# Turning pixels through three PSUM banks, another order of the token products, and table steps placed among the attention

### What is the reference?

```python
tokens = patchify(shifted_concat(x), 16)              # (32, 16, 3840): five shifts of three channels
h = layernorm(tokens) * gamma + beta                  # over the 3840
h = h @ W_tok + b_tok                                 # (32, 16, 192)
h = concatenate([h, txt], axis=1)                     # (32, 48, 192): 16 image and 32 text tokens
h = h + attention(layernorm(h))                       # 12 heads of 16
h = h + ffn(layernorm(h))                             # 8-bit codes; the activation is a table of 64 entries

def ffn(a):
    acc1 = clip(round(a / 0.02), -128, 127) @ W1.T + b1          # 768 hidden
    g = gelu_lut[clip(round(acc1 * M1) - 10, -128, 127) + 128]
    return ((g + 120) @ W2.T) * (0.01 * 0.01) + b2
```

### Which lines change?

The pixels' turning uses three banks instead of two, and a bias row is issued in parts between single turns instead of whole after each tile's three. The token products take VectorE's six chunks first and wait for GpSimd's three only ahead of those. Parts 1 to 4 of the table become six parts, one in each of six rounds of attention, between the keys and the row sums. Two runs of filler products are shortened, from 16 to 13 and from 4 to 2.

```diff
@@ -92,6 +92,10 @@
 Y_BANKS = (0, 1, 3, 7, 0, 1)
 B_QT = 2
 HID_BANKS = (4, 5, 6, 0, 1)
+
+XT_BANKS = (0, 1, 4)
+BIAS_AFTER = {2: ((0, 0, 9),), 3: ((1, 0, 3),), 4: ((1, 3, 6),), 5: ((1, 6, 9),), 6: ((2, 0, 4),), 7: ((2, 4, 9),),
+              8: ((3, 0, 4),), 9: ((3, 4, 9),), 10: ((4, 0, 4),), 11: ((4, 4, 9),)}
 OUT_BANKS = (3, 7)
 
 
@@ -672,7 +676,7 @@
                 for c0 in range(0, NCH, 3):
                     j = 3 * t + c0 // 3
                     act.wait_ge(xt_ps, j + 1)
-                    a.copy(xt[:, t, c0:c0 + 3, :], ps[0:KC, j % 2, 0:3 * P].rearrange("p (c k) -> p c k", c=3)).then_inc(xt_act, 1)
+                    a.copy(xt[:, t, c0:c0 + 3, :], ps[0:KC, XT_BANKS[j % 3], 0:3 * P].rearrange("p (c k) -> p c k", c=3)).then_inc(xt_act, 1)
 
             centre(0)
             centre(1)
@@ -964,22 +968,24 @@
                     then(v.tensor_scalar(thr[:, :], thr[:, :], MAGIC - LUT_SHIFT, None, ALU.subtract))
                     then(v.tensor_tensor(thr[:, :], thr[:, :], kf[:, :], ALU.is_lt))
                     then(v.tensor_tensor(thr[:, :], thr[:, :], th0[:, :], ALU.add))
+                if part == 2:
                     then(v.tensor_scalar(nz[:, :], df[:, :], 0.0, None, ALU.not_equal))
                     then(v.tensor_reduce(lcol[:, 0:1], nz[:, :], AX.X, ALU.add))
-                if part == 2:
+                if part == 3:
                     then(v.tensor_tensor(nz[:, :], nz[:, :], thr[:, :], ALU.mult))
                     then(v.tensor_reduce(lcol[:, 1:2], nz[:, :], AX.X, ALU.add))
                     then(v.tensor_copy(steps_i[:, :], lcol[:, 0:1]))
-                if part == 3:
+                if part == 4:
                     then(v.tensor_scalar(tfast[:, :], b1f[:, :], -1.0, lcol[:, 1:2], ALU.mult, ALU.add))
                     v.tensor_scalar(afast[:, :], tfast[:, :], -1.0, 0.5, ALU.mult, ALU.add)
                     v.tensor_tensor(tall[:, :, :], thr[:, :].unsqueeze(1).broadcast_to([P, FC, LUT]),
                                     b1f[:, :].unsqueeze(2).broadcast_to([P, FC, LUT]), ALU.subtract)
-                if part == 4:
-
+
+                if part == 5:
                     then(v.tensor_scalar(lcol[:, 3:4], lcol[:, 0:1], 1.5, None, ALU.is_gt))
                     v.tensor_scalar(lcol[:, 4:5], lcol[:, 2:3], -1.0, 1.0, ALU.mult, ALU.add)
                     then(v.tensor_scalar(lcol[:, 5:6], lcol[:, 3:4], -0.5, 0.5, ALU.mult, ALU.add))
+                if part == 6:
                     v.tensor_tensor(lcol[:, 6:7], lcol[:, 4:5], lcol[:, 3:4], ALU.mult)
                     then(v.tensor_tensor(lcol[:, 7:8], lcol[:, 5:6], lcol[:, 2:3], ALU.mult))
                     v.tensor_scalar(sfin[:, :], lcol[:, 6:7], lcol[:, 2:3], S_OUT, ALU.add, ALU.mult)
@@ -997,13 +1003,12 @@
                 dve.wait_ge(h_ready, hi)
                 layernorm_stats(tiles, then)
                 v.tensor_scalar(var1[:, lo:hi], mv[:, lo:hi, 1], EPS, None, ALU.add).then_inc(lnv_ready, 1)
-                steps_of_table(n)
+                if n == 0:
+                    steps_of_table(0)
                 dve.wait_ge(lns_ready, n + 1)
                 for t in tiles:
                     normalize(t)
 
-            steps_of_table(3)
-            steps_of_table(4)
             dve.wait_ge(dmask_ready, 6)
 
             def own_keys(i):
@@ -1053,6 +1058,9 @@
                     row_max(i + buf, buf)
                 if exists(i + 2):
                     own_keys(i + 2)
+
+                if 0 < i <= 12:
+                    steps_of_table(i // 2)
                 if not exists(i + 2):
                     shift_last()
                 row_sum(i, 0)
@@ -1203,36 +1211,37 @@
                           gbw[:, :, :, :, :].rearrange("p k s x c -> p (k s) x c")[:, :, xm:WIN:NXM, :],
                           start=(xm == 0), stop=(xm == NXM - 1))
             last.then_inc(gbp_ps, 1)
-            keep_clock(16, 0)
-
-            def turn_windows(t):
+            keep_clock(13, 0)
+
+            def turn_windows(j):
+
+                t, c0 = j // 3, j % 3 * 3
                 pe.wait_ge(centred[t], 3)
-                for c0 in range(0, NCH, 3):
-                    j = 3 * t + c0 // 3
-                    if j >= 2:
-                        pe.wait_ge(xt_act, j - 1)
-                    for k in range(3):
-                        last = tr(ps[0:KC, j % 2, k * P:(k + 1) * P], xc[:, t, (c0 + k) * KC:(c0 + k + 1) * KC], ident[:, :])
-                    last.then_inc(xt_ps, 1)
-
-            def bias_row(n, s):
-
-
+                if j >= 3:
+                    pe.wait_ge(xt_act, j - 2)
+                for k in range(3):
+                    last = tr(ps[0:KC, XT_BANKS[j % 3], k * P:(k + 1) * P], xc[:, t, (c0 + k) * KC:(c0 + k + 1) * KC], ident[:, :])
+                last.then_inc(xt_ps, 1)
+
+            def bias_row(n, first, end):
+
+                s = ORDER[n]
                 pe.wait_ge(w_in[s], 16 * 6)
-                for ch in range(NCH):
+                for ch in range(first, end):
                     j = (n * NCH + ch) % 4
                     last = mm(ps[32 * j:32 * j + 32, 3, 0:E], gbp[:, 1, s, ch:ch + 1].broadcast_to([KC, 32]), wa[:, s, ch],
                               start=(n == 0 and ch < 4), stop=(n == NS - 1 and ch >= NCH - 4),
                               tile_position=(0, 32 * j), skip_group_check=True)
-                if n == NS - 1:
+                if n == NS - 1 and end == NCH:
                     last.then_inc(bpart_ps, 1)
 
             pe.wait_ge(consts_ready, 1)
             pe.wait_ge(gbp_ready, 1)
-            for n in range(TT):
-                turn_windows(n)
-                bias_row(n, ORDER[n])
-            bias_row(NS - 1, ORDER[NS - 1])
+            for j in range(3 * TT):
+                turn_windows(j)
+                for part in BIAS_AFTER.get(j, ()):
+                    bias_row(*part)
+
             def turn_weights(u):
 
                 if u >= 2:
@@ -1247,12 +1256,14 @@
                 last.then_inc(wt_ps, 1)
 
             def tokens(t):
-                for ch in range(NCH):
-                    last = mm(ps[:, 4 + t, 0:E], xt[:, t, ch], we[:, ch], start=(ch == 0), stop=(ch == NCH - 1))
+
+                for ch in (*range(CP, NCH), *range(CP)):
+                    if t == 0 and ch == 0:
+                        pe.wait_ge(folded, NS)
+                    last = mm(ps[:, 4 + t, 0:E], xt[:, t, ch], we[:, ch], start=(ch == CP), stop=(ch == CP - 1))
                 last.then_inc(tok_ps, 1)
 
             pe.wait_ge(xt_act, TT * 3)
-            pe.wait_ge(folded, NS)
             pe.wait_ge(we_ready, NCH - CP)
             turned = 0
             for t in range(TT):
@@ -1268,7 +1279,7 @@
             pe.wait_ge(brow_ready, 1)
             for t in range(TT):
                 turn(pe, t, T - TT + t)
-                keep_clock((0, 0, 2, 4)[t], 3)
+                keep_clock((0, 0, 2, 2)[t], 3)
 
             pe.wait_ge(wqkv_in, 16 * 4)
             pe.wait_ge(hnt_ready, T)
```

### Where does the old version spend its time?

The page is one execution under the profiler, slowest core; times in us unless marked ns, Lnnn a source line. Parts: engine busy times, 40 slices in busy tenths (PEclk is TensorE's granted clock), DMA queues, the critical chain, the costliest instruction groups (busy, mean ns, idle before and its releaser), DMA issues.

```text
span 145.3 us, 4705 instructions
## 1 busy us (share of the span) xinstructions
PE 134.3 (92%) x1892; PEld 111.1 (76%) x1892; DVE 105.5 (73%) x275; ACT 82.2 (57%) x197; POOL 83.0 (57%) x109
## 2 busy tenths in 40 slices
PE   7989998999999979899999999998999999899960
PEld 5169755789968967788888888886889996667660
DVE  5719999997998388787878787878901899990630
ACT  0046496966863554656575747486875046866710
POOL 7991798977859166665757484848300000666561
PEclk9999999999999999999999999999999999999998
DMA  2999999920000000000000000000000000000025
GB/s 54 305 314 231 252 269 295 288 68 5 0 0 0 5 0 5 0 5 5 2 5 5 0 5 0 5 7 5 0 5 0 0 5 0 2 2 0 31 82 217
DMA packets 4936, 8.98 MB, mean 62 GB/s; under 512 B 1489, under 2 KB 2546, under 8 KB 4914
## 3 DMA queue, kind: packets, MB, share of 16 engines
q1 hardware_dynamic: 4050, 6.71, 16.8%
q10 hardware_dynamic: 816, 1.78, 4.5%
q0 software_dynamic: 48, 0.20, 0.3%
HBM read 7.50 MB, written 1.18 MB: 60 GB/s over the span
## 4 chain that ended last, share of the span: by engine, by line
PE 67%; DVE 18%; ACT 6%; issue 3%; POOL 3%; DVEq 0%; ACTq 0%; POOLq 0%
PE ps L1186 9%; PE ps L1296 7%; PE ps L1311 7%; PE ps L1348 7%; PE ps L1366 5%; PE ps L1251 4%; PE ps L1454 4%; PE ps L1292 4%; PE ps L1467 3%; PE ps L1196 3%; PE ps L1334 3%; DVE stats L1079 3%; DVE h L1075 2%; PE ps L1215 2%; PE ps L1224 2%
## 5 line engine op out<-in xcount | busy, mean ns | idle before, releaser
L602 POOL TENSOR_TENSOR xs_mem<-xs_mem,rs 128x576 f32<-128x576 f32 x15 | 17.0, 1152 | 12.8 <-DVE rs L1037 12.8
L595 POOL TENSOR_TENSOR wa_mem<-wa_mem,mx 128x576 f32<-128x576 f32 x15 | 17.3, 1152 | 10.3 <-DVE mx L1029 10.2
L751 ACT COPY wa_mem<-ps 128x192 f32<-128x192 f32 (+1 forms) x32 | 12.3, 403 | 15.4 <-PE ps L1348 14.9
L1186 PE MATMUL ps<-ones 128*128 128x128 f32 x126 | 19.5, 309 | 1.0 <-POOL ones L508 1.0
L1186 PEld LDWEIGHTS ps<-ones 128*128 128x128 f32 x126 | 17.9, 220 | 1.6 <-POOL ones L508 1.0
L622 POOL TENSOR_TENSOR h<-h,cb 128x192 f32<-128x192 f32 x12 | 6.7, 591 | 21.3 <-DVE qb L1109 21.3
L1035 DVE TENSOR_REDUCE rs<-xs_mem 128x12 f32<-128x576 f32 x16 | 11.6, 723 | 6.6 <-ACT xs_mem L741 6.6
L1022 DVE TENSOR_TENSOR wa_mem<-ps,dmask 128x576 f32<-128x576 f32 x16 | 12.0, 753 | 4.0 <-PE ps L1334 4.0
L1348 PE MATMUL ps<-ident,xs_mem 128*128 128x128 f32 x96 | 13.5, 277 | 0.6 <-POOL xs_mem L602 0.6
L1311 PE MATMUL ps<-wqkv,hnt_mem 96*64 96x96 f32 x256 | 12.3, 249 | 1.5 <-DVE wa_mem L1015 1.1
L1311 PEld LDWEIGHTS ps<-wqkv,hnt_mem 96*64 96x64 f32 x256 | 10.9, 137 | 2.2 <-issue 1.1
(11 more groups left out here) (172 smaller groups left out, 281.4 us busy)
## 6 DMA issues: line engine op xcount, KB each, us to landing
wa_mem<-in_L_tok_W SPq DMA_DIRECT2D x14, 108.0 KB, 6.8
h<-in_txt SPq DMA_DIRECT2D x1, 768.0 KB, 8.1
wa_mem<-in_L_tok_W ACTq DMA_DIRECT2D x6, 108.0 KB, 7.9
w1i<-in_L_ffn_W SPq DMA_DIRECT2D x1, 576.0 KB, 8.1
w2i<-in_L_ffn_W SPq DMA_DIRECT2D x1, 576.0 KB, 7.7
out_h<-wa_mem SPq DMA_DIRECT2D x3, 192.0 KB, 2.5
wa_mem<-in_L_tok_W SPq DMA_DIRECT2D x7, 72.0 KB, 7.3
xs_mem<-in_x ACTq DMA_DIRECT2D x1, 432.0 KB, 5.8
```

The source lines that it names most:

```text
L595: gp.tensor_tensor(sm[:, buf], sm[:, buf], mx[:, buf].unsqueeze(2).broadcast_to([P, HEADS, NTOK]), ALU.subtract).then_inc(shifted, 1)
L602: gp.tensor_tensor(pr[:, i % 4, :, 0:NTOK], pr[:, i % 4, :, 0:NTOK], rs[:, buf].unsqueeze(2).broadcast_to([P, HEADS, NTOK]), ALU.mult).the ...
L751: a.copy(pt[:, buf, pairs], ps[:, bank, 0:count * P].rearrange("p (j m k) -> p j m k", j=count, m=2)[:, :, :, 0:NTOK]).then_inc(pt_ready, 1)
L1186: mm(ps[:, bank, 0:P], ones[:, :], ones[:, :], start=True, stop=True)
```

### How fast was the old version?

| quantity | value |
|---|---|
| time before, median of 3 runs | 147.73 us (147.22 to 148.04) |
| profiled execution, its own time | 147.07 us |
| profiled execution, its span | 145.3 us |
| PE busy | 134.3 us (92%) |
| DVE busy | 105.5 us (73%) |
| ACT busy | 82.2 us (57%) |
| POOL busy | 83.0 us (57%) |
| PE busy from 46 to 60 us, 60 to 74, 74 to 88 | 12.50, 13.59, 13.95 of 14 us |
| granted clock, whole execution | 0.996 |

### What was predicted before the run?

The prediction took VectorE's chunks to bound the start of the tokens and TensorE to bound attention. Its sum was 147.73 - 0.5 - 0.85 - 0.4 + 0.05 = 146.03 us, range 145.2 to 147.2.

### Did it help?

New time over old: 0.9937, so faster.

| kernel | median | lowest to highest, runs | ratio to before (95%) |
|---|---|---|---|
| before | 147.43 us | 146.58 to 148.04, 20 | |
| changed | 146.68 us | 145.95 to 147.50, 20 | 0.9937 (0.9919 to 0.9956) |

The change makes the kernel faster by 0.6%, 0.75 us by the medians and 0.93 us by the ratio (0.0063 of 147.43), where 1.70 us were forecast (147.73 to 146.03 us). The profiled execution took 146.72 us, its span is 144.9 us (145.3 before); PE is busy 134.6 us, DVE 107.0, ACT 82.4, POOL 82.6.

A forecast was written before the change was run, and what follows sets the result against it.

The forecast's parts named there:

- The tokens start at 26.1 us, and the second token tile profits by 0.5 us: Between turned pixels and first projection: back-to-back copies start tokens near 26.1 us, not 27.78; only the second tile gains, 0.5 us.
- VectorE is busy without a gap until the variance: In the token tiles: VectorE has no gap before the variance, so the first tile is still finished at about 34.1 us.
- Without table steps the third tile's normalization follows its power: 0.85 us: Before the first projection: normalization started at 41.76 us though its power ended at 40.87; without table steps between, 0.85 us gained.
- The terms simply add: Whole kernel: gains of 0.5, 0.85 and 0.4 us and a charge of 0.05 us were summed to 146.03 us.
- Half of the last fillers: 0.4 us: Ahead of the first projection: half the filler products at 44.90 us go; it then waits for ScalarE's copy, about 0.4 us earlier.
- The table's parts vanish in attention: In attention: six parts land in VectorE's waits; only the thresholds' part overruns, about 0.5 us, hidden by TensorE; 0.05 us charged.

### Why was the prediction right in its direction and too large?

The measured gain is 0.75 us by the medians (147.43 to 146.68 us), 0.93 by the ratio; 1.70 were forecast (147.73 to 146.03 us). **The gain is smaller because the change takes back two parts of it: the bias rows in pieces make TensorE late with the turned pixels, and a stall on VectorE in the feed-forward is 0.54 us longer.** With the bias rows issued whole the changed kernel took 146.01 us; with three waits on VectorE as well, on semaphores passed long before, it took 145.50 us, 1.9 us under the kernel before. That the median lies in the forecast range, 145.2 to 147.2 us, is in part luck: the range is wide enough to hold also the pixels' and tokens' part of the change alone (147.08 us), and the 147.73 us that the sum starts from, a median of three runs, was 0.30 us above that of twenty.

- *The tokens start at 26.1 us, and the second token tile profits by 0.5 us.* Wrong. I let ScalarE's copies run back to back, with the bias rows free in the gaps. But when TensorE changes from turns to bias products it loads no weights for 0.18 us, and on the way back for 0.30 us; 19 changes instead of 7 cost 4.5 us instead of 1.6. From the first turn to the last copy it took 11.26 us in the changed kernel, 10.35 before, and 8.46 with three banks and whole rows, where the tokens did start at 26.20 us. The squares came 0.6 us later, the variance waited 0.44 us for them, and in this pair of executions the term was 0: the second tile was finished at 35.41 us, 35.39 before.
- A bias row's product takes 32 columns of the array (`tile_position` in the code), a turn 108. The Trainium skill, "TensorEngine Tiling (Array Packing)", section "Tiling Modes", says that changing the tiling mode, and not only the tile, drains TensorE. The trace has a gap at each of the 19 changes, 0.18 us one way and 0.30 us the other, and none between two turns in a row; that draining fills it no run shows.
- *The first run of fillers, cut from 16 to 13.* It stands in no term of the sum. From the first turn to the end of the second tile it took 19.44 us in the changed kernel and 19.13 before, so the turning as changed is 0.31 us slower; what makes up for it are turns that start earlier (15.97 and 16.26 us). That start differs between executions, 15.46 to 16.59 us in six with 13 fillers, 16.26 and 17.16 in two with 16, so the 0 of this pair is not that of all. With the turning, the tokens' order and the 13 fillers alone the kernel took 147.08 us, ratio 0.9975 (0.9948 to 1.0002).
- *VectorE is busy without a gap until the variance.* True before, by a hair: it took the first square at 27.59 us without a wait, 0.98 us behind the last copy's end, and a square takes ScalarE about 1 us. A later copy had no slack to use: with the table's steps alone moved, in an execution whose turns start 0.90 us later, the variance waited 0.94 us. (The prediction's 34.1 us for the end of the first tile is the start of its last instruction; it ends at 34.49.)
- *Without table steps the third tile's normalization follows its power: 0.85 us.* Right for the third tile (0.84 us), too large for what counts: the fourth tile's end moved by 0.59 us, as the third tile's normalization, which now waits for its power, is 0.64 us long, against 0.38 us when the power was there.
- *The terms simply add.* They do not. Before, TensorE's turning of the text with its fillers and VectorE's last normalization ended at nearly the same time (44.56 and 44.59 us). With the table's steps alone moved the kernel took 147.85 us, ratio 1.0004 (0.9979 to 1.0029): VectorE was 0.61 us faster, TensorE turned the fourth tile 0.41 us behind it, and from the end of the second tile to the projection 0.29 us were gained (10.21 us, 10.50 before). In the changed kernel TensorE starts the tokens 0.37 us earlier and turns the fourth tile right behind its normalization again (44.05 and 44.00 us).
- *Half of the last fillers: 0.4 us.* Right: 0.32 us in the trace; with four again the median was 147.01 us, 0.33 us more.
- *The table's parts vanish in attention.* Right: from the first projection to the output projection 64.91 us, 64.93 before.
- *Behind the attention nothing changes.* Unsaid, and wrong. With the steps moved VectorE's stream has three wait records fewer (356, not 359), and the third group's `bq` starts 0.63 us instead of 0.28 us after its factor and is longer itself (0.56 and 0.37 us); TensorE's hidden products follow 0.54 us later. It is in all four kernels with the steps moved and no waits added, and in neither of the two without; three waits put ahead of the attention, on semaphores passed long before, take it away (146.01 to 145.50 us with whole rows). That `bq` is record 320 of VectorE's stream in the four, 323 in the two, and 322 with the waits. So it goes with the place of these instructions in the stream, and not with the table's steps themselves; what happens there, no record names.
- The stretch stands just ahead of the branch on the number of table steps (`If` in the code). The Trainium skill, "Runtime: NRT & Kernel Launch", section "Instruction fetch mechanics", says that instructions are fetched in blocks, ahead and in sequence, and that a branch out of the loaded blocks stalls. The branch itself starts only 0.60 us behind the start of `bq`; whether a block came late here, no run shows.

The sum of this pair of traces: 0 up to the second tile, 0.59 to the end of the fourth normalization, 0.32 for the last fillers is the 0.91 us by which the projection starts earlier; less 0.54 in the feed-forward it is 0.37. The medians differ by 0.75 us, and the profiled execution of the kernel before lies 0.36 us under its median. That the rest is the earlier start of the turns would fit, and no run shows it.

### What carries over to other kernels?

Work put into another engine's gaps is not free when it differs in shape: count the changes in the profile's "issue" waits before cutting it into pieces. Where two chains end together, shorten both or expect little of one, and look behind the change too: moving instructions can move a stall that lies far from them. A wait on a semaphore passed long before is a cheap way to test that.

### What did the runs show of the hardware?

The fillers at the start run at one rate for some microseconds and then at a higher one, and the moment differs from execution to execution of nearly the same front. The windows of the kernel before, filler products alone (stretch; busy us and records of TensorE's products and of its weight loads; granted clock; DMA share; GB/s):

```profile
...
13.00:14.00 1.00, 1.00 (x7) 1.00 (x7) 1.00 1.06 228
...
15.00:16.00 1.00, 1.00 (x11) 1.00 (x11) 1.00 1.04 258
16.00:17.00 1.00, 0.43 (x4) 0.23 (x3) 1.00 1.06 254
...
```

And of the kernel with the table's steps alone, whose fillers are the same:

```profile
...
15.00:16.00 1.00, 1.00 (x6) 1.00 (x6) 1.00 1.02 247
16.00:17.00 1.00, 1.00 (x9) 1.00 (x8) 1.00 1.07 265
...
```

There are 11 records against 6 in the same stretch (a filler leaves two); the first turns start at 16.26 and 17.16 us, although the granted clock reads 1.00 in both, and TensorE did nothing but fillers from 10.8 us on in both. Where the copies have no slack this reaches the token tiles: the second is finished at 35.39 and 36.29 us, 0.90 us apart like the turns. The 20 runs of the kernel before are spread over 1.46 us; that this start is the reason in each of them is not shown. With whole rows the turns may start late (16.55 us in the profiled execution, 15.97 in the changed kernel) without VectorE waiting, and six runs lie within 0.12 us.
